# Four graph layers on one core: edge passes of two units, five couples' ramps on VectorE, a ramp ring of six, new instruction orders

## The diff under test

Units are handled in couples. VectorE takes the minimum for two units in one instruction of 2048 columns, and `edges_ready` and `edges_used` count couples. The ramps of couples 5, 10, 15, 20 and 25 are made by VectorE (`add`, then `is_gt` 0, from f32 to bf16) and no longer by ScalarE. The ramp ring has 6 buffers. The tables of all four engines are replaced; a period has 111 steps where it had 288.

```diff
--- before.py
+++ after.py
@@ -83,8 +83,9 @@
     PER = 3
     GROUPS = [range(g, min(g + PER, T)) for g in range(0, T, PER)]
     ROOT = float(O3) ** -0.5
-    B_RING, P_RING, P0_RING, R_RING, S_RING = 6, 4, 3, 5, 3
+    B_RING, P_RING, P0_RING, R_RING, S_RING = 6, 4, 3, 6, 3
     PV_LAG = 2
+    OWN_RAMPS = (5, 10, 15, 20, 25)
     nc.disable_value_cache = True
 
     PAIR_UNITS = U3 // 2
@@ -93,6 +94,10 @@
 
         g, J, e = w // T, w % T // 2, w % 2
         return 2 * (g // 2) + e, g % 2, J
+
+    def ramps_before(c):
+
+        return 2 * sum(1 for a in range(c) if a not in OWN_RAMPS)
 
     def side(h):
 
@@ -289,9 +294,10 @@
         s1_loaded = [signal(f"s1_loaded{h}", 16) for h in range(H1)]
         sumA_made = signal("sumA_made", 3)
         sumA_ready = signal("sumA_ready", 3)
-        ramp_ready = signal("ramp_ready", U1)
-        edges_ready = signal("edges_ready", U1)
-        edges_used = signal("edges_used", U1)
+        ramp_ready = signal("ramp_ready", U1 - 2 * len(OWN_RAMPS))
+        ramp_own = signal("ramp_own", len(OWN_RAMPS)) if OWN_RAMPS else None
+        edges_ready = signal("edges_ready", U1 // 2)
+        edges_used = signal("edges_used", U1 // 2)
         sumB_ready = signal("sumB_ready", H1)
         elu_min = signal("elu_min", 1)
         elu_exp = signal("elu_exp", 1)
@@ -354,31 +360,30 @@
             for f in range(-1, NB + 2):
                 period(f % 3, there(f), there(f - 1), there(f - 2), there(f + 1))
 
-        STEPS = 288
+        STEPS = 111
         AHEAD = 2
-        ON_PE = dict(self2=0, sum2=[0, 0, 0, 0, 0, 0, 0, 1], turn_back=29, sum1=[21, 33, 47, 50, 52, 54, 56, 59],
-                     turn3=70, project3=76, project3_rest=101, maxima3=104, shift3=109, turn0=[2, 21], targets0=[34,
-                     39], project0=[47, 54, 56], sources0=[70, 111], unit0=[148, 154, 158, 161, 170, 171, 178, 184],
-                     turn1=198, project1=223, sources1=268, maxima1=247, spread1=278, turn2=284, project2=287,
-                     scores3=[118, 135, 156, 163, 175, 181, 187, 192, 196, 208, 210, 238, 257, 273, 284, 287],
-                     values3=[146, 156, 173, 177, 187, 189, 192, 200, 208, 225, 241, 260, 273, 286, 287, 287],
-                     unit1=[0, 1, 4, 21, 36, 40, 43, 46, 46, 49, 50, 50, 50, 52, 55, 58, 59, 60, 61, 63, 72, 72, 73,
-                     73, 76, 85, 95, 105, 121, 123, 123, 124])
-        ON_ACT = dict(self2=0, sum1=[46, 53, 68], turn3=66, project3=76, wide3=[76, 88], turn0=[3, 6], project0=[46,
-                      56, 60], prepare0=116, unit0=[118, 118, 118, 124, 129, 133, 135, 138], elu=145, turn1=174,
-                      project1=196, sources1=231, exps1=242, cut1=[248, 269], cut1_second=[287, 287], turn2=243,
-                      first2=284, second2=285, exp3=[99, 113, 121, 123, 131, 131, 141, 142, 146, 149, 150, 150, 154,
-                      158, 166, 166, 168, 170, 171, 174, 184, 193, 197, 207, 212, 220, 227, 230, 238, 243, 269, 272],
-                      out3=[154, 171, 223, 287], ramps=[0, 0, 0, 2, 6, 7, 18, 30, 44, 45, 46, 46, 47, 49, 49, 52, 55,
-                      58, 59, 64, 65, 65, 67, 70, 71, 88, 88, 89, 90, 91], ramps_ahead=[287, 287])
-        ON_DVE = dict(mask3=78, finish3=5, residual3=64, out2=0, stats2=0, relu2=50, lengths3=89, maxima3=100,
-                      shift3=104, top0=[6, 15], z0=[85, 121], shift0=102, unit0=[133, 134, 134, 142, 158, 170, 178,
-                      178], finish1=139, divide1=180, elu1=197, finish0=188, top1=218, maxima1=227, shifts1=229,
-                      columns1=[229, 236], cut1=[242, 260], cut1_third=[286, 287], rest2=251, low2=261, unit1=[0, 0,
-                      0, 0, 1, 5, 9, 9, 12, 17, 23, 29, 37, 42, 44, 46, 48, 55, 61, 66, 67, 68, 75, 77, 82, 83, 85,
-                      92, 101, 110, 114, 122], head1=[1, 15, 39, 64, 68, 83, 102, 128], affine2=31, norm3=66,
-                      tail3=125, norm1=209, norm0=191)
-        ON_POOL = dict(rstd2=44, rstd_tail=90, rstd3=55, adjacency=47, rstd_f=283, rstd0=196)
+        ON_PE = dict(self2=22, sum2=[0, 0, 0, 0, 3, 3, 10, 19], turn_back=30, sum1=[26, 31, 34, 35, 36, 36, 37, 37],
+                     turn3=41, project3=46, project3_rest=52, maxima3=51, shift3=53, turn0=[0, 3], targets0=[14, 29],
+                     project0=[33, 34, 36], sources0=[40, 48], unit0=[75, 76, 76, 77, 78, 78, 78, 79], turn1=91,
+                     project1=93, sources1=95, maxima1=94, spread1=96, turn2=97, project2=103, scores3=[53, 56, 59,
+                     66, 70, 72, 76, 80, 85, 89, 92, 94, 97, 103, 108, 110], values3=[57, 62, 66, 70, 73, 76, 81, 86,
+                     90, 93, 95, 100, 103, 109, 110, 110], unit1=[0, 0, 0, 1, 4, 8, 11, 13, 20, 20, 21, 21, 25, 25,
+                     27, 28, 43, 44, 46, 47, 53, 55, 56, 56, 58, 61, 63, 63, 67, 70, 71, 72])
+        ON_ACT = dict(self2=11, sum1=[19, 21, 21], turn3=21, project3=27, wide3=[28, 31], turn0=[3, 4], project0=[11,
+                      14, 20], prepare0=51, unit0=[51, 51, 53, 56, 56, 57, 58, 59], elu=70, turn1=70, project1=75,
+                      sources1=78, exps1=78, cut1=[80, 80], cut1_second=[85, 87], turn2=80, first2=83, second2=97,
+                      exp3=[33, 34, 35, 37, 39, 40, 42, 44, 48, 48, 52, 52, 57, 60, 63, 63, 63, 63, 68, 69, 71, 72,
+                      77, 78, 79, 79, 81, 82, 91, 91, 98, 102], out3=[51, 67, 81, 106], ramps=[0, 1, 2, 2, 3, 4, 5, 6,
+                      44, 7, 8, 9, 11, 49, 12, 14, 16, 24, 59, 27, 29, 31, 32, 70, 35, 38, 39, 42, 45, 46],
+                      ramps_ahead=[105, 107])
+        ON_DVE = dict(mask3=39, finish3=24, residual3=31, out2=22, stats2=22, relu2=29, lengths3=43, maxima3=45,
+                      shift3=47, top0=[20, 23], z0=[42, 48], shift0=53, unit0=[62, 62, 63, 63, 64, 67, 68, 68],
+                      finish1=64, divide1=78, elu1=82, finish0=81, top1=85, maxima1=94, shifts1=95, columns1=[95,
+                      102], cut1=[105, 105], cut1_third=[110, 110], rest2=107, low2=110, unit1=[0, 0, 1, 1, 5, 5, 7,
+                      7, 9, 13, 14, 15, 15, 17, 19, 21, 35, 36, 37, 42, 43, 46, 50, 51, 51, 53, 53, 56, 56, 59, 60,
+                      61], head1=[5, 12, 18, 24, 45, 51, 58, 62], affine2=25, norm3=34, tail3=57, norm1=88, norm0=81,
+                      ramps=[2, 8, 16, 42, 52])
+        ON_POOL = dict(rstd2=29, rstd_tail=46, rstd3=38, adjacency=105, rstd_f=102, rstd0=97)
 
         def rows(dram, b):
             return dram[bass.ds(b, 1)].rearrange("b (t p) d -> p (b t) d", p=P)
@@ -409,7 +414,7 @@
             def spread_sources(b, h):
 
                 if h >= S_RING:
-                    sp.wait_ge(edges_ready.sem, edges_ready.of(b, (h - S_RING + 1) * T))
+                    sp.wait_ge(edges_ready.sem, edges_ready.of(b, (h - S_RING + 1) * T // 2))
                 elif edges_ready.any_before(b):
                     sp.wait_ge(edges_ready.sem, edges_ready.before(b))
                 sp.dma_start(s1row[:, h % S_RING, :], s1_dram[h:h + 1].broadcast_to([P, N])) \
@@ -600,7 +605,8 @@
                 h, jt = u // T, u % T
                 if u == 0 and y2_rested.any_before(b):
                     pe.wait_ge(y2_rested.sem, y2_rested.before(b))
-                pe.wait_ge(edges_ready.sem, edges_ready.of(b, u + 1))
+                if u % 2 == 0:
+                    pe.wait_ge(edges_ready.sem, edges_ready.of(b, u // 2 + 1))
                 if jt == 0 and h:
                     pe.wait_ge(sumB_ready.sem, sumB_ready.of(b, h))
                 if jt == 0 and h % (H1 // 2) == 0:
@@ -611,7 +617,8 @@
                                      edges[:, u % B_RING, t * P:(t + 1) * P],
                                      vh_parts[:, jt, h, :, :, :].rearrange("p k a c -> p (k a c)"),
                                      start=(jt == 0 and t % 4 == 0), stop=(jt == T - 1), skip_group_check=True)
-                last.then_inc(edges_used.sem, 1)
+                if u % 2:
+                    last.then_inc(edges_used.sem, 1)
 
             def layer2_turn(b, n):
                 pe.wait_ge(x2_ready.sem, x2_ready.of(b))
@@ -885,7 +892,7 @@
 
                 h, jt = u // T, u % T
                 if u >= R_RING:
-                    act.wait_ge(edges_ready.sem, edges_ready.of(b, u - R_RING + 1))
+                    act.wait_ge(edges_ready.sem, edges_ready.of(b, (u - R_RING) // 2 + 1))
                 elif edges_ready.any_before(b):
                     act.wait_ge(edges_ready.sem, edges_ready.before(b))
                 act.wait_ge(s1_loaded[h].sem, s1_loaded[h].of(b))
@@ -950,7 +957,7 @@
             def period(r, f, k, m, n):
                 for s in range(STEPS):
                     for c in range(AHEAD, U1 // 2):
-                        if f is not None and s == ON_ACT["ramps"][c - AHEAD]:
+                        if f is not None and c not in OWN_RAMPS and s == ON_ACT["ramps"][c - AHEAD]:
                             ramp_unit(f, 2 * c)
                             ramp_unit(f, 2 * c + 1)
```

(36 more changed lines are left out.)

## What the kernel has to compute

```python
x = _layernorm(x + L0(x, adj))      # one head: leaky_relu(s_i + t_j), softmax over neighbours, relu
h = einsum('bni,hio->bhno', x, W)   # layer 1, 8 heads of 16 columns
e = leaky_relu(e_i[:, :, :, None] + e_j[:, :, None, :], 0.2) * time_weights
e = where(adj == 0, -inf, e)
out = elu(einsum('bhij,bhjo->bhio', softmax(e), h))
x = _layernorm(x + out)
x = _layernorm(x + L2(x, adj))      # mean over neighbours, a self term, layer norm, relu
x = _layernorm(x + L3(x, adj))      # 4 heads, scores = Wh Wh^T / sqrt(32), softmax over neighbours
```

## Baseline

| | before |
|---|---|
| time, median of 3 runs | 2925.72 us (2923.22 to 2929.9) |
| profiled execution, its own time | 2931.08 us |
| span of its trace | 2929.4 us |
| TensorE busy | 2560.1 us (87%) |
| ScalarE busy | 2138.4 us (73%) |
| VectorE busy | 1933.6 us (66%) |
| TensorE's mean granted clock | 0.951 |

### Its profile

One profiled execution on the slowest core, in us unless ns is written; L12 is line 12 of the kernel. 1 busy time (PEld: TensorE's weight loads), 2 busy tenths in 40 slices (PEclk: granted clock), 3 DMA queues, 4 the chain that ended last, 5 costly groups with the idle time before them and its releaser, 6 DMA issues.

```text
span 2929.4 us, 58404 instructions
## 1 busy us (share of the span) xinstructions
PE 2560.1 (87%) x24150; PEld 1624.2 (55%) x24289; DVE 1933.6 (66%) x4258; ACT 2138.4 (73%) x2369; POOL 158.0 (5%) x103
## 2 busy tenths in 40 slices
PE   4668998979899898989989898898989989798967
PEld 3557466564746546475564647556474655647242
DVE  2578668494875849487584957759485674949341
ACT  2759687695877868587786868779686877958624
POOL 0000000000000000000000000000000000000000
PEclk9779999999999998999999999999999999998979
DMA  5404040220404022040402204031220402101000
GB/s 104 116 14 119 1 114 18 66 66 21 103 8 109 23 59 65 9 120 12 102 30 59 66 8 117 15 88 45 54 71 8 117 16 66 37 23 37 8 8 8
DMA packets 187819, 156.07 MB, mean 53 GB/s; under 512 B 136224, under 2 KB 170016, under 8 KB 186528
## 3 DMA queue, kind: packets, MB, share of 16 engines
q1 hardware_dynamic: 186272, 118.76, 14.6%
q0 software_dynamic: 1280, 33.56, 5.6%
HBM read 143.39 MB, written 42.47 MB: 63 GB/s over the span
## 4 chain that ended last, share of the span: by engine, by line
PE 54%; ACT 17%; DVE 14%; issue 13%; SPq 1%; DMA 0%; POOL 0%; ACTq 0%; DVEq 0%; POOLq 0%
PE kp L720 13%; ACT ramp L892 12%; PE fp L551 8%; PE kp L706 8%; PE kp L699 7%; PE kp L652 4%; DVE weight L1180 3%; PE fp L610 2%; PE kp L649 2%; PE kp L592 1%; PE fp L501 1%; ACT weight L939 1%; PE fp L494 1%; DVE x L1051 1%; PE fp L625 1%
## 5 line engine op out<-in xcount | busy, mean ns | idle before, releaser
L892 ACT ACTIVATE ramp<-s1row,tbig 128x1024 bf16<-128x1024 f32 x1024 | 1092.6, 1141 | 113.3 <-DVE weight L1180 113.3
L939 ACT ACTIVATE weight<-kp,shift 128x1024 f32<-128x1024 f32 x512 | 544.0, 1108 | 374.3 <-PE kp L706 322.5
L1180 DVE TENSOR_TENSOR weight<-ramp,AT 128x1024 bf16<-128x1024 bf16 x1024 | 656.8, 686 | 118.2 <-PE fp L610 74.5
L610 PE MATMUL fp<-vh_parts,weight 128*128 128x102 bf16 x8192 | 454.6, 214 | 155.4 <-DVE vh L1188 92.1
L610 PEld LDWEIGHTS fp<-vh_parts,weight 128*128 128x128 bf16 x8192 | 415.5, 101 | 236.5 <-issue 144.5
L720 PE MATMUL kp<-weight,w 128*33 128x512 f32 x2048 | 485.2, 600 | 0.4 <-ACT weight L939 0.4
L706 PE MATMUL kp<-shared 32*128 32x512 f32 x2048 | 294.2, 644 | 0.0
L699 PE MATMUL kp<-AT,big 128*128 128x512 bf16 x885 | 246.3, 384 | 37.6 <-DVE shift L1302 15.7
L551 PEld LDWEIGHTS fp<-h,weight 128*128 128x128 f32 x2048 | 238.2, 194 | 69.0 <-issue 57.3
L720 PEld LDWEIGHTS kp<-weight,w 128*33 128x33 f32 x2048 | 100.6, 110 | 308.8 <-issue 297.1
L551 PE MATMUL fp<-h,weight 128*128 128x129 f32 x2048 | 251.5, 281 | 10.3 <-DVE weight L1109 10.3
(11 more groups left out here) (172 smaller groups left out, 2586.1 us busy)
## 6 DMA issues: line engine op xcount, KB each, us to landing
s1row<-s_rows_dram SPq DMA_DIRECT2D x128, 512.0 KB, 4.2
adj_bf_dram<-in_adj_dram POOLq DMA_DIRECT2D x16, 2048.0 KB, 13.0
x<-in_x_dram SPq DMA_DIRECT2D x16, 512.0 KB, 7.9
out_dram<-elu SPq DMA_DIRECT2D x16, 512.0 KB, 3.2
s_rows_dram<-weight SPq DMA_DIRECT2D x16, 32.0 KB
weight<-in_L_gnn_a_dram SPq DMA_DIRECT2D x2, 128.0 KB, 9.5
AT<-adj_bf_dram SPq DMA_TRANSPOSE x16, 12.6
rhs<-in_L_gnn_W_dram SPq DMA_DIRECT2D x3, 64.0 KB, 5.5
```

Of the source, the lines that this page charges most:

```text
L610: last = pe.matmul(fp[:, 1 + t // 4, col:col + 2 * PARTS * C1], edges[:, u % B_RING, t * P:(t + 1) * P], vh_parts[:, jt, h, :, :, :].rearr ...
L892: act.activation(ramp[:, u % R_RING, :], s1row[:, h % S_RING, :], ACT.Relu, bias=tbig1[:, jt, h:h + 1], scale=BIG).then_inc(ramp_ready.sem, 1)
L939: act.activation(weight3[:, w % P_RING, :], kp[:, 1 + 2 * (w % 2):3 + 2 * (w % 2), :].rearrange("p a n -> p (a n)"), ACT.Exp, bias=shift3[ ...
L1180: dve.tensor_tensor(edges[:, u % B_RING, :], ramp[:, u % R_RING, :], AT[:, third, jt, :], ALU.min) \
```

## Expected

VectorE and ScalarE, not TensorE, were taken to bound the edge stage. From 2926 us, 55 us for ScalarE's ramps and 10 us for orders, ring and VectorE's extra work came off, giving about 2860 us, range 2790 to 2940.

## On the chip

New time over old: 0.9557, so faster.

The kernel with the change takes 2797.39 us (median of 4 runs, 2795.68 to 2798.93) against 2927.76 us for the kernel before in the same comparison: a ratio of 0.9557, 95% interval 0.954 to 0.9573, or 130 us less.

What follows compares the result with a forecast made beforehand.

Steps and rivals of the forecast that it cites:

- ScalarE's relief: Edge stage: 10 of 64 ramps per graph leave ScalarE, so the ramps' 350 us on the path shrink by 55 us.
- everything else: Edge stage: new orders and ring of six, mostly offset by VectorE's extra work in the tight stretch, give 10 us together.
- What bounds the edge stretch: Edge stage, 1108 to 1168 us: VectorE busy 57.5 and ScalarE 55.0 of 60 us bound it, not TensorE, idle 11.3 us.
- this filling: Edge stage: scores begin while edge units still run and fill TensorE's 11 us of idle time per graph.
- VectorE's own costs: On VectorE: moved ramps add 112 to 136 us, passes of two save 78 us; it ends 35 to 60 us busier.
- The strongest way to slower: Edge stage: VectorE, 96% busy, becomes the limit; at 1.1 us per ramp it gains 98 us, about 2970 us; slower 0.18.

## Afterwards

### Why the prediction was right in direction and 63 us too cautious

**How it came out.** The forecast was 2860 us with a range of 2790 to 2940; the kernel took 2797 us, 7 us inside the range. Its sum was 55 us for ScalarE's relief and 10 us for everything else. Neither term is what the runs show. The new order tables alone made the kernel slower, and so did the moved ramps under the old tables, so the direction came out partly by luck.

**The cause.** The gain of 130 us comes from the parts together. With the kernel before at 2928 us, the runs in sequence are: new order tables alone 3010 us; with a ramp ring of six instead of five 2883 us; with ten of 64 ramps per graph moved to VectorE as well 2798 us; with the pass of two on top 2797 us. So the new orders with their sixth buffer gave 45 us, the moved ramps 85 us, and the pass of two nothing in that place. (Without the moved ramps it cost 22 us, 2906 against 2883 us; the cause of that stays open.) The same moved ramps in the old orders, with the ring of six, took 2992 us, and with the pass of two 2985 us. Only the new orders let the moved ramps pay: -85 us under the new orders, against +64 us (ring of six included) under the old ones.

**Which engine was late.** The waits show what turned between the two orders; that this is why the sign turns is inferred from them. In the kernel before, ScalarE stood 113 us for VectorE's edge passes ahead of its ramps, and the edge passes stood only 40 us for ramps: VectorE was the later of the two. Moving ramps to it in the old orders raised ScalarE's wait to 248 us, lowered VectorE's to 24 us, and the time rose. With the new orders and the ring of six, all ramps still on ScalarE, it is the other way round: ScalarE waits for no edge pass, and the edge passes stand 245 us for ramps. Moving ramps there cut that wait to 123 us (single passes), and the time fell.

**What bounds the edge stretch** (first to last edge pass of a graph). The prediction said that VectorE and ScalarE bound it, not TensorE; for the kernel before that fits, with VectorE and ScalarE busy for 75 of the 83 us each. But it charged nearly all of the wait to ScalarE, by the chain of waits (12% ramps, 3% edge passes), though the row of the ramps that it read had their 113 us of idle time put down to VectorE.

**The relief of ScalarE, 55 us.** This was the ramps' 350 us of the chain times 10/64. It is the step that failed. In the old orders the moved ramps, with their cost to VectorE and the ring of six, were a loss of 64 us; in the new ones they were a gain of 85 us, cost to VectorE included. A share of the chain is no price per ramp: how much of a ramp's time returns depends on what else stands at the same place. Under the new orders 11.4 us of ramps per graph left ScalarE and 5.3 us per graph came back (85 us over 16 graphs), about half of the work that was moved; in the period that was cut, the edge stretch went from 101.0 to 95.2 us.

**The new orders, the ring and VectorE's added work together, 10 us.** This term was mis-sized: with no ramp moved, the orders and the ring gave 45 us. The orders move work of layer 3 on TensorE into the edge stretch: in one period the score matmuls inside it went from 1.1 to 5.7 us, and the value matmuls from none to 7.6 us. The rest of the period, which TensorE fills almost without a gap, fell from 89.3 us to 69.8 us, while the edge stretch grew only from 83.3 us to 93.3 us. The prediction named this filling and gave it no size of its own.

**The clock.** The prediction read a granted clock of 0.86 to 0.91 in the edge stretch and had no term for it. In the period that was cut, the clock of that stretch went from 0.90 to 0.98, and the same matmuls of a period take 154.8 us where they took 160.0. That is about half of the 9.5 us that this period lost. Over the whole run, 38 of the 85 us of the moved ramps are TensorE's busy time for the same 24289 matmuls (2581.1 to 2543.2 us, mean granted clock 0.947 to 0.959), and 46 us are its idle time.

**The ring of six.** The prediction saw no separate worth in it. Under the new orders it is worth 126 us: VectorE leaves the edges for some 23 us in the middle of a graph, ScalarE with five buffers then stood for 7.4 us at the next ramp, and copies that TensorE needed stood in the queue behind (120 us of waiting over the run). With six that wait is 10 us.

**VectorE's own costs.** A ramp on VectorE was put at 0.70 to 0.85 us and took 0.749 us (113 us in all). The pass of two was to save 78 us of busy time, from a fixed part of 0.15 us per pass. The length of single instructions bears this out: 1.220 us against twice 0.686 us. But consecutive passes overlap, and the busy time fell only from 656.8 to 613.3 us, 43.5 us. VectorE therefore ended 73 us busier, not 35 to 60. Here the Trainium skill, "Vector Engine (DVE) Microarchitecture Reference", section 5.2, says that a VectorE operation keeps some 75 ns of fixed cost after queue overlap. The trace agrees in size: three passes of two took 3.49 us on end and six single ones 3.69 us, 0.067 us per instruction saved, and by the busy totals it is 0.085 us (43.5 us over 512).

**The strongest way to slower.** The prediction gave 2970 us for VectorE as the limit of the stretch. With the old order tables the time went there, to 2985 us with passes of two and 2992 us without; with the new tables it did not. The price that it used for a ramp on VectorE, 1.1 us, was too high: with ramps of 0.749 us the old tables got there all the same.

**Left open.** Which moves among the new tables do the work (the hole in the edges, the earlier scores, or the places of the other layers' work) was not tried apart. Nor was the full change tried with a ring of five, or the ring of six alone in the old orders, so that the 64 us there are not split between ring and ramps. In the old orders the ten moved ramps were placed at one set of steps only, so that another placement might cost less than 64 us. What raised the granted clock was not tried by itself.

### What to carry to other kernels

When two engines are about equally busy in a stretch, look at which of them waits for the other before moving work between them. In this kernel moving it to the engine that the other stood waiting for cost time (113 us of waits one way against 40 the other), and moving the same work under orders in which the receiving engine did the waiting (245 us against none) gained 85 us. The chain of waits gives no price for such a move. Before a new order is judged, look at how far each engine must run ahead in it: an order that parks one engine on other work needs buffers for that long, and one buffer too few undid more than the order gave. Count short instructions of an engine that run on end by their busy time, not by the length of one.

### What the runs showed of the hardware

Merging two short VectorE instructions that run on end saved less than half of what their single lengths promise. These lines are edge passes in VectorE's timeline, first three passes of two after the change:

```profile
1101.70 3.49 DVE L1203 TENSOR_TENSOR weight<-ramp,AT 128x2048 bf16<-128x2048 bf16 x3
```

and then six single passes of the kernel before:

```profile
1109.26 3.69 DVE L1180 TENSOR_TENSOR weight<-ramp,AT 128x1024 bf16<-128x1024 bf16 x6
```

1.163 us per couple against 1.230 us, where the lengths of single instructions (1.220 and 0.686 us) would have said 0.15 us apart. A tensor-scalar pass over 1024 f32 with a per-partition scalar and bf16 output took 0.749 us, 0.056 us longer than the pass with a constant and f32 output (0.693 us); the two differ in more than the scalar. TensorE's granted clock in the edge stretch stood between 0.87 and 0.98 in the eight kernels, and did not go by TensorE's busy share of the stretch: it was 0.92 with the old orders, moved ramps and passes of two, where TensorE was busy for 69.6 of 86.8 us, and 0.87 with the new orders alone, where it was busy for 94.1 of 108.6 us:

```profile
1103.00:1189.80 86.80, 69.64 (x962) 59.76 (x959) 79.34 (x148) 65.26 (x74) 7.24 (x4) 0.92 0.24 63
1119.10:1227.70 108.60, 94.12 (x1082) 70.91 (x1079) 79.52 (x177) 84.20 (x94) 6.04 (x3) 0.87 0.16 46
```

In the rest of the period, where TensorE ran almost without a gap, it was 1.00 in all of them.
